# Finishing query tile 0 of the last two heads first, in a transformer block with dense experts on eight cores

### What is the reference?

```python
mod = (silu(c) @ wmod).reshape(4, 6, 1, -1)
sa, ca, ga, sb, cb, gb = (mod[:, i] for i in range(6))
ga = (2 * (ga >= 0) - 1) * maximum(abs(ga), 0.25)
gb = (2 * (gb >= 0) - 1) * maximum(abs(gb), 0.25)
h = layernorm(x) * (1 + ca) + sa
q, k, v = rope(h @ wq), rope(h @ wk), h @ wv      # 16 heads of 128
p = softmax(causal_mask(q @ k.T / 128))
x = x + ga * sum_over_heads((p @ v) @ wo)
h = layernorm(x) * (1 + cb) + sb
probs = softmax(h @ router_w.T)
rw, sel = top_k(probs, 8); rw = rw / sum(rw)
for e in range(32):                               # every expert, weight 0 if not chosen
    acc += (silu(h @ w_gate[e]) * (h @ w_up[e])) @ w_down[e] * w_e
x = x + gb * acc
```

### Which lines change?

- Heads 14 and 15 now both take query tile 0 first. TensorE scores head 15 early, ahead of head 13's product with the values, and goes on in the order tile 0 of both heads, then tile 1 of both; head 15's probabilities lie in buffers of their own.
- For these two heads GpSimd scales the probabilities by the inverse sums (`scale_last`); ScalarE did this before.
- The inverse deviation of the second norm is worked out by GpSimd as a power of -0.5; before it was a square root on ScalarE, with a table load, and a reciprocal on VectorE.
- The bounds of the gates take fewer VectorE instructions.
- The first expert steps are group 0 and group 1 of tile 0, then both of tile 1 (`ORDER`). The transpositions of hidden values begin at step 4 and the down products at step 5, two at a time until they have caught up.
- GpSimd starts on group 2's low parts after tile 1's tokens are ready (`h2lo_done`), and the matmuls on the idle tile around the norms go from 9, 3, 2 to 1, 2, 0.

```diff
...
+ORDER = [(g, t) for t in range(QT) for g in range(2)] + [(g, t) for g in range(2, GROUPS) for t in range(QT)]
 EPS = 1e-5
 SA, CA, GA, SB_, CB, GB = range(6)
 TILES = [1, 0]
 LAST_TILES = [0, 1]
-HV = 3
-UNFUSED = 2
+HV = 5
+UNFUSED = 3
+TURNS = {s: [s - 2] for s in range(6, STEPS + 2)}
+TURNS.update({4: [0, 1], 5: [2, 3]})
+DOWNS = {s: [s - 3] for s in range(7, STEPS + 3)}
+DOWNS.update({5: [0, 1], 6: [2, 3]})
 ERING = 4
...
 LATE = H - 3
-WARM_FIRST, WARM_TURN, WARM_NORM = 12, (2, 12), (9, 3, 2)
+WARM_FIRST, WARM_TURN, WARM_NORM = 12, (2, 12), (1, 2, 0)
+LASTS = [(m, t) for t in LAST_TILES for m in (H - 2, H - 1)]
...
-BK_LOGIT = 6
+BK_H2 = [[0, 5], [4, 6]]
+BK_LOGIT = 7
 BK_OUT = [7, 6]
 
...
+
+        def score_of(m, t):
+
+            if m == H - 1:
+                return PS[:, (BK_Q, BK_S[0])[t], 0:KEYS[t]]
+            return PS[:, BK_S[t], 0:KEYS[t]]
+
+        def prob_of(m, t):
+
+            if m == H - 1:
+                return prob[:, 0, KEYS[0]:2 * KEYS[0]] if t == 0 else cosx[:, 0:T]
+            return prob[:, t, 0:KEYS[t]]
+
+        def turned_of(m, t):
+
+            if m == H - 1:
+                return probT[:, 2:4, 0:P] if t == 0 else sinx[:, 0:T].rearrange("p (k q) -> p k q", q=P)
+            return probT[:, 0:KEYS[t] // P, t * P:(t + 1) * P]
...
                 pe.wait_ge(rotlo_done, m + 1)
                 for t in tiles(m):
-                    reach(pe, exped, place(m - 1, t))
-                    if t == 0:
-                        reach(pe, aolo_done, min(m - 1, LATE))
+                    if m < H - 1:
...
-            def attend_last(t):
-
-                g, j = divmod(H - 1, VG)
-                pe.wait_ge(pt_out, place(H - 1, t))
+            def attend_last(m, t):
+
+                g, j = divmod(m, VG)
+                pe.wait_ge(pt_out, place(m, t))
+                pe.wait_ge(aolo_done, H - 2)
+                if m == H - 2 and t == 0:
+                    pe.wait_ge(gates_kept, 1)
                 blocks = KEYS[t] // P
                 for k in range(blocks):
-                    last = nc.tensor.matmul(last_out[t], vals[:, g % 2, k, j * D:(j + 1) * D],
-                                            probT[:, k, t * P:(t + 1) * P], start=(k == 0), stop=(k == blocks - 1))
+                    last = nc.tensor.matmul(last_out[m, t], vals[:, g % 2, k, j * D:(j + 1) * D],
+                                            turned_of(m, t)[:, k, :], start=(k == 0), stop=(k == blocks - 1))
                 last.then_inc(pv_done, 1)
 
-            def project_last(t):
-                m, tok = H - 1, slice(t * P, (t + 1) * P)
-                pe.wait_ge(aolo_done, H + t)
-                pe.wait_ge(kept, 1)
-                pe.wait_ge(wlo_o, H)
+            def project_last(m, t):
+                tok = slice(t * P, (t + 1) * P)
+                pe.wait_ge(aolo_done, nth(m, t))
+                pe.wait_ge(wlo_o, m + 1)
+                if t > 0:
+                    pe.wait_ge(exped, place(H - 1, t))
 
                 mm3(last_y[t], ao_hi[:, m % 2, tok], ao_lo[:, m % 2, tok], o_hi[:, m % VG, :], o_lo[:, m % VG, :],
-                    t > 0, True, shared=True).then_inc(projected, 1)
+                    t > 0 and m == H - 2, m == H - 1, shared=True).then_inc(projected, 1)
 
             def project_o(m):
...
-            turn_prob(H - 1, LAST_TILES)
-            attend_last(0)
-            project_o(H - 2)
-            attend_last(1)
-            for t in LAST_TILES:
-                project_last(t)
+            turn_prob(H - 3, tiles(H - 3))
+            score(H - 2)
+            pe.wait_ge(ld_gates, 16)
+            pe.wait_ge(silu_c, 2)
+            pe.wait_ge(roped, H)
+            modulation_rows()
+            score(H - 1)
+            attend_v(H - 3)
+            turn_prob(H - 2, [0])
+            project_o(H - 4)
+            turn_prob(H - 2, [1])
+            attend_last(H - 2, 0)
+            project_o(H - 3)
+            turn_prob(H - 1, [0])
+            project_last(H - 2, 0)
+            attend_last(H - 1, 0)
+            attend_last(H - 2, 1)
+            project_last(H - 1, 0)
+            turn_prob(H - 1, [1])
+            project_last(H - 2, 1)
+            attend_last(H - 1, 1)
...
             pe.wait_ge(ld_router, 16)
             turn_h2(0)
-            keep_warm(WARM_NORM[1], BK_T[0])
+            keep_warm(WARM_NORM[1], BK_T[1])
             route(0)
-            keep_warm(WARM_NORM[2], BK_T[0])
-            gate_up(0, 0, between=lambda: turn_h2(1))
+            keep_warm(WARM_NORM[2], BK_T[1])
+            gate_up(0, 0)
             gate_up(0, 1)
+            gate_up(1, 0, between=lambda: turn_h2(1))
+            gate_up(1, 1)
             route(1)
-            for s in range(1, STEPS + 3):
+            for s in range(2, STEPS + 3):
                 if s < STEPS:
                     gate_up(s, 0)
                     gate_up(s, 1)
-                if 2 <= s < STEPS + 2:
-                    turn_hv(s - 2)
-                if s >= 3:
-                    if s == 3:
-                        pe.wait_ge(shifted, 1)
-                    down(s - 3)
+                for i in TURNS.get(s, []):
...
-            def last_high(t):
-                act.wait_ge(pv_done, H + t)
-                copy(ao_hi[:, (H - 1) % 2, t * P:(t + 1) * P], last_out[t]).then_inc(aohi_done, 1)
+            def last_high(m, t):
+                act.wait_ge(pv_done, nth(m, t))
+                act.wait_ge(projected, m - 1)
+                copy(ao_hi[:, m % 2, t * P:(t + 1) * P], last_out[m, t]).then_inc(aohi_done, 1)
 
             def out_high(m):
...
+            for t in tiles(H - 3):
+                pt_copy(H - 3, t)
+            rot_high(H - 1)
+            exp(H - 2, 0)
+            split_o(H - 1)
+            exp(H - 2, 1)
+            exp(H - 1, 0)
+            pt_copy(H - 2, 0)
+            out_high(H - 3)
+            pt_copy(H - 2, 1)
+            last_high(H - 2, 0)
+            exp(H - 1, 1)
             pt_copy(H - 1, 0)
-            out_high(H - 2)
+            last_high(H - 1, 0)
+            last_high(H - 2, 1)
             pt_copy(H - 1, 1)
-            last_high(0)
-            load_table(2, ACT.Sqrt)
-            last_high(1)
-
-
-            for t in range(QT):
+            last_high(H - 1, 1)
+
+
+            def tokens2(t):
                 tok = slice(t * P, (t + 1) * P)
-                deviation(3 + t, rstd2[:, t:t + 1], meanvar2[:, t, 1:2])
-                if t == 0:
-                    for turn in NORM_TURNS:
-                        split_expert(*turn)
-                else:
-                    load_table(3, ACT.Silu)
                 act.wait_ge(cols_ready, 4 * C)
                 act.wait_ge(h2_turned, t + 1)
                 shift_scale(h2_f[:, 1, tok], PS[:, BK_H2[t][1], 0:P], 2, 1).then_inc(h2_act, 1)
                 act.wait_ge(h2_act, t + 1)
                 act.wait_ge(h2_dve, t + 1)
                 copy(h2_hi[:, :, tok], h2_f[:, :, tok]).then_inc(h2hi_done, 1)
+
+            tokens2(0)
+            load_table(2, ACT.Silu)
+            split_expert(*NORM_TURNS[0])
...
                 if s == 0:
+                    split_expert(*NORM_TURNS[1])
+                if s == 1:
 
                     act.wait_ge(shifted, 1)
                     nc.scalar.activation(ex[:, :, :], logit[:, :, :], ACT.Silu).then_inc(ex_done, 1)
-                if s >= 2:
-                    hv_high(s - 2)
+                for i in TURNS.get(s, []):
+                    hv_high(i)
...
+
+                settle(nc.vector.tensor_scalar(gsign[:, :], g, 0.0, -0.5, ALU.is_ge, ALU.add))
+                nc.vector.scalar_tensor_tensor(gabs[:, :], gsign[:, :], 2.0, g, ALU.mult, ALU.mult).then_inc(gate_sized, 1)
+
+            def bound_gate(n):
+
+                dve.wait_ge(gate_sized, 1 + n)
+                nc.vector.scalar_tensor_tensor(gate[:, n, :], gabs[:, :], 0.25, gsign[:, :], ALU.max,
+                                               ALU.mult).then_inc(gate_ready, 1)
+                dve.wait_ge(gate_ready, 1 + n)
+
+            def times_gate(dst, src, n):
+                settle(nc.vector.scalar_tensor_tensor(dst, src, 2.0, gate[:, n, :], ALU.mult, ALU.mult))
+
+            def take_gates():
                 dve.wait_ge(rows_done, 1)
-                settle(nc.vector.tensor_copy(gate[:, :, :], PS[:, BK_ROWS, :].rearrange("p (n m) -> p n m", n=2)))
-
-            def bound_gate(n):
-
-                g = gate[:, n, :]
-                nc.vector.tensor_scalar(gsign[:, :], g, 0.0, 2.0, ALU.is_ge, ALU.mult)
-                settle(nc.vector.scalar_tensor_tensor(gabs[:, :], g, -1.0, g, ALU.mult, ALU.max))
-                settle(nc.vector.tensor_scalar(gabs[:, :], gabs[:, :], 0.25, None, ALU.max))
-                nc.vector.scalar_tensor_tensor(g, gsign[:, :], -1.0, gabs[:, :], ALU.add, ALU.mult).then_inc(gate_ready, 1)
-                dve.wait_ge(gate_ready, 1 + n)
+                size_gate(PS[:, BK_ROWS, 0:M])
```

(151 more changed lines are left out.)

67 lines of the change are left out of this document (33 added, 34 removed).

### What does the profiler show before the change?

How to read it: one execution, slowest core, us unless ns; L and a number is a source line. 1 busy time by engine, 2 the same in 40 slices (tenths; PEclk the granted TensorE clock), 3 DMA queues, 4 the chain that set the end, 5 groups by cost and what they waited for, 6 DMA issues and landing times.

```text
span 209.5 us, 3657 instructions; the slowest of 8 cores (206.4 to 209.5 us)
## 1 busy us (share of the span) xinstructions
PE 195.4 (93%) x1196; PEld 170.0 (81%) x1196; DVE 139.6 (67%) x325; ACT 140.2 (67%) x303; POOL 129.2 (62%) x80
## 2 busy tenths in 40 slices
PE   7299999989999999999999999987989999999993
PEld 2067778878898898789888899873979999999993
DVE  2569899766975677596668779578395535352654
ACT  3462677988798899768878978768346576574230
POOL 0056837898978999997679950007038877986000
PEclk9969999999999999999999999999699999999998
DMA  6999930899203006009400000000600663520001
GB/s 154 277 305 330 324 107 3 207 267 298 84 0 100 3 0 193 12 6 224 173 3 0 2 3 0 0 3 0 205 22 0 228 223 108 199 75 0 0 3 50
DMA packets 6498, 21.96 MB, mean 105 GB/s; under 512 B 848, under 2 KB 1360, under 8 KB 6480
## 3 DMA queue, kind: packets, MB, share of 16 engines
q1 hardware_dynamic: 6480, 21.73, 34.0%
HBM read 21.46 MB, written 0.26 MB: 104 GB/s over the span
## 4 chain that ended last, share of the span: by engine, by line
PE 53%; DVE 17%; POOL 12%; issue 8%; ACT 5%; DMA 4%; SPq 1%; DVEq 0%; ACTq 0%; POOLq 0%
PE PS L378 15%; PE PS L379 13%; PE PS L380 13%; POOL rot_lo L1117 4%; DMA id_f<-ident 4%; DVE sinx L902 3%; DVE sinx L901 3%; POOL rot_f L1144 3%; PE PS L455 3%; PE PS L579 3%; DVE o_lo L891 2%; PE PS L441 2%; POOL gu_lo L1117 2%; ACT prob L682 1%; POOL qk_lo L1117 1%
## 5 line engine op out<-in xcount | busy, mean ns | idle before, releaser
L1117 POOL TENSOR_TENSOR gu_lo<-raw_gu,gu_hi 128x768 fp32r<-128x768 f32 x16 | 29.5, 1860 | 23.5 <-ACT gu_hi L616 23.5
L1117 POOL TENSOR_TENSOR rot_lo<-rot_f,rot_hi 128x768 fp32r<-128x768 f32 x14 | 25.8, 1841 | 11.4 <-ACT rot_hi L616 11.4
L1144 POOL TENSOR_TENSOR rot_f<-cosx,sinx 128x768 f32<-128x768 f32 x14 | 28.0, 2000 | 3.8 <-DVE sinx L902 3.7
L1083 DVE SCALAR_TENSOR_TENSOR hv<-PS,w_tok,sil 128x96 f32<-128x96 f32 x56 | 13.9, 310 | 23.7 <-PE PS L380 23.7
L898 DVE TENSOR_TENSOR cosx<-PS,rope_sb 128x768 f32<-128x768 f32 x16 | 15.3, 957 | 18.4 <-PE PS L380 18.3
L682 ACT ACTIVATE prob<-PS,negmax 128x512 f32<-128x512 f32 (+1 forms) x32 | 18.3, 577 | 12.0 <-DVE negmax L909 11.9
L1117 POOL TENSOR_TENSOR qk_lo<-raw_qk,qk_hi 128x512 fp32r<-128x512 f32 x16 | 21.8, 1363 | 2.6 <-ACT qk_hi L616 2.5
L378 PE MATMUL PS<-h_hi,qk_hi 128*128 128x512 f32 (+1 forms) x64 | 22.1, 345 | 0.7 <-DVE sinx L902 0.4
L378 PE MATMUL PS<-gu_hi,h_hi 128*128 128x384 f32 x64 | 22.5, 352 | 0.1
L380 PE MATMUL PS<-gu_hi,h_lo 128*128 128x384 f32 x64 | 22.2, 346 | 0.0
L379 PE MATMUL PS<-gu_lo,h_hi 128*128 128x384 f32 x64 | 22.2, 346 | 0.0
(11 more groups left out here) (123 smaller groups left out, 564.8 us busy)
## 6 DMA issues: line engine op xcount, KB each, us to landing
raw_gu<-wgu SPq DMA_DIRECT2D x8, 768.0 KB, 6.8
raw_qk<-wqk SPq DMA_DIRECT2D x8, 512.0 KB, 4.8
raw_d<-wd SPq DMA_DIRECT2D x8, 384.0 KB, 6.0
raw_v<-wv SPq DMA_DIRECT2D x4, 512.0 KB, 9.8
raw_o<-wo SPq DMA_DIRECT2D x4, 512.0 KB, 10.1
wcols_sb<-wcols SPq DMA_DIRECT2D x2, 512.0 KB, 9.5
rope_sb<-rope SPq DMA_DIRECT2D x1, 768.0 KB, 10.8
xn<-x SPq DMA_DIRECT2D x2, 256.0 KB, 3.9
```

Of the source, the lines that this page charges most:

```text
L1083: last = nc.vector.scalar_tensor_tensor(hv[:, s % HV, cols], PS[:, BK_UP[s % 2], cols], w_tok[:, t, g * GE + e:g * GE + e + 1], sil[:, s % ...
L1117: return nc.gpsimd.tensor_tensor(dst, src, hi.bitcast(F32), ALU.subtract)
L1144: nc.gpsimd.tensor_tensor(rot_f[:, :], cosx[:, :], sinx[:, :], ALU.add).then_inc(rotated, 1)
```

### How fast was the old version?

| | |
|---|---|
| time, median of 3 runs | 210.78 us (210.28 to 211.22) |
| the profiled execution | 211.32 us, span of the slowest core (core 3) 209.5 us |
| spans of the eight cores | 206.4 to 209.5 us |
| granted TensorE clock, mean | 0.980 to 0.992 of full speed |
| PE busy | 195.4 us (93%) |
| weight loads / VectorE / ScalarE / GpSimd busy | 170.0 / 139.6 / 140.2 / 129.2 us |

### Faster or slower?

Slower: a run takes 2.4% more time than it did.

| | before | after |
|---|---|---|
| time, median | 210.78 us (210.28 to 211.77, 5 runs) | 216.11 us (5 runs: 215.37 to 216.43 in four, 231.2 in one) |
| ratio to before, 95% interval | | 1.0238 (1.0205 to 1.027): slower |
| the profiled execution, span of its slowest core | 211.32 us, 209.5 us (core 3) | 216.43 us, 214.6 us (core 4) |
| granted clock by core, mean | 0.980 to 0.992 | 0.966 to 0.984 |
| PE busy | 195.4 us | 196.2 us |

The run of 231.2 us was a slow one, with a granted clock of 0.81 to 0.93 on four cores, and like every slow run it is left out of the ratios.

A forecast was written before the change was run, and what follows sets the result against it. TensorE was taken to bound heads and expert steps, with only the passage between them shortenable. A gain of 5.8 - 1.3 - 0.8 = 3.7 us from 210.78 us gave 207.1 us, range 205.0 to 209.8.

The forecast's parts named there:

- tile 0's gate 2.7 us earlier: Passage from heads to expert steps: tile 0's gated output was expected near 137.3, where its gate started at 139.99.
- GpSimd now waits, which gives 1.3 us back: Tile 1's norm: 1.72 us against tile 0's 0.41 because GpSimd worked on a low part; its waiting now returns 1.3 us.
- The later steps keep what was won: Expert steps after the early ones: bound by TensorE, so they were claimed to keep the whole gain of 3.7 us.
- The upper bound of 5.8 us: Passage into the expert steps: 3.7 us from earlier tile 1 logits plus 2.1 us for one more step's 12 matmuls.
- the 3.7 us of the forecast: Whole kernel: net gain, 5.8 us less 1.3 for a fallen clock and 0.8 for holes in the heads.
- its logits 3.7 us earlier: End of tile 1's chain: logits near 147.0, where the router's product ended at 150.70, with one more step done.
- the 1.36 us assumed: Last heads: time of a 128x512 GpSimd operation, against ScalarE's scale at 0.61; four in a row open about 0.8 us of holes.
- The 1.3 us charged for it: Early expert steps: cost of a clock fallen because TensorE has fewer filler matmuls, about 1.3 us.
- The prediction's rival way to be slower: Head 15's tile 1 waits for GpSimd behind VectorE's list, early steps at half clock: 212.5 us; slower given 0.08.

### Why was the prediction wrong?

The forecast was 207.1 us, 3.7 us faster; measured were 216.11 us, ratio 1.0238 (1.0205 to 1.027), 5.3 us slower.

**The main cause is a wait for the wrong scaling.** The forecast put tile 0's gate 2.7 us earlier, which takes it that TensorE's transposition of head 15's tile 0 waits for its own scaled probabilities. As the change is written it waits for the scaling of tile 1 as well: `place(m - H + 2, t)` looks up the tile order of heads 0 and 1, which is the reverse of that of heads 14 and 15. On the profiled core tile 0's scaling ended at 133.78, tile 1's at 138.34, and TensorE started at 138.39, 1.97 us of idle time behind its last work. After the hole twelve products took 2.93 us, where 1.60 us is their time at a granted clock of 1.00, and the clock over the next 10 us was 0.83. All eight cores had the hole; on five the clock fell behind it, on three it stayed at 1.00. On these three, the router's product of tile 1 came 22.8 us behind the modulation rows (TensorE's products of c, in both kernels behind the scores of head 14), on the five 23.9 to 24.1 us, and before the change 20.5 on seven cores. With this threshold alone put right the ratio went from 1.0238 to 1.0074 (1.0043 to 1.0104): 1.64%, 3.5 us of the 5.0 that the ratio makes. Tile 0's gate then stood 9.9 us behind the modulation rows on every core (138.96 - 129.07 on core 2), where it stood at 11.9 before the change (139.99 - 128.11 on core 3) and 13.9 in the change (142.79 - 128.90 on core 4): 2.0 of the 2.7 us were there once the threshold was right. The line, `pe.wait_ge(scaled_last, place(m - H + 2, t))`, belongs to the change, though not to the part of the diff that is printed, and the forecast did not work its number out.

**"GpSimd now waits, which gives 1.3 us back": the collision was moved, not removed.** Tile 1's norm did fall from 1.72 to 0.42 us. But the low parts that GpSimd no longer makes then, it makes during the routing. There three operations of 64 columns took 1.35, 1.19 and 1.75 us, each until one of GpSimd's operations of 1.8 us ended; in the kernel before, only one operation of the routing met GpSimd (`picked`, 1.36 us). With GpSimd held back until the first weighing, two of them took 0.23 us each. The Trainium skill, page "SBUF — State Buffer", section "Who interferes with whom", states that a VectorE instruction with two inputs in SBUF contends with a GpSimd instruction that reads SBUF, and that the one issued second blocks until the first is through. The trace agrees: the stretched operations have both inputs in SBUF and end 0.07 to 0.08 us after GpSimd's, while `hv<-PS,sil`, with one input in PSUM, stayed at 0.56 us beside GpSimd.

**"The later steps keep what was won": the load of the weights was left out.** The chain is long. GpSimd's wait puts group 2's low parts at 153.13, where they stood at 142.68; their raw buffer is the next load's; group 2's down weights are issued behind that load at 157.20 (before: 146.95), and ScalarE, which takes its work in order, stood 4.8 us for them with the high parts of the hidden values behind. Routing and load are two limits in a row. The earlier load alone gained nothing (1.0296, 1.0233 to 1.0359), since it set GpSimd on VectorE's weighing, 2.52 us for 1.03. Holding GpSimd back alone gained nothing that can be told (1.0205, 1.0152 to 1.0257). With the threshold right, both together took the ratio from 1.0074 to 0.9999 (0.9962 to 1.0035), another 1.6 us. That ends the slowdown: 3.5 + 1.6 us against 5.0. How the 1.6 us divide is not settled: the threshold with GpSimd held back, without the early load, gave 1.0055 (1.0025 to 1.0085), which overlaps the intervals on both sides, and the threshold with the early load, GpSimd not held back, was not run. The traces show that holding GpSimd back brings the first transposition of hidden values 2.5 us earlier on every core, and that with the late load TensorE then waits up to 2.76 us for the next. With the threshold right, the late load cost time on the four cores where this wait was 2.45 us or more and the clock fell behind it (80.9 to 81.6 us from the modulation rows to the end, against 78.8 to 79.2 on the others, where it was 1.35 to 1.55 us).

**The upper bound of 5.8 us was too high.** With all three costs gone (threshold right, GpSimd held back, load early; below, the three edits) the kernel only equals the one before, so the 3.7 us of the forecast were not there even then. The traces show these parts:

- Tile 1 was not moved forward. Counted from the modulation rows, its norm starts at 17.0 us in the kernel with the three edits (147.01 - 130.04) and started at 16.9 us before (144.99 - 128.11). The forecast had its logits 3.7 us earlier. Its router's product began at 20.2 us (150.20 - 130.04) where it began at 21.9, 1.8 us earlier, of which 1.3 us are the shorter norm; the other seven cores had it at 20.5 before.
- The base was one core with a fallen clock. On core 3 the router's product of tile 1 began at 21.9 us from the modulation rows (150.03 - 128.11), on core 4 of the same run at 20.5 us (147.46 - 126.97). 1.4 us of the 3.7 were this one core's. From the modulation rows to the end core 3 took 81.4 us and the other seven 79.9; with the three edits the eight took 78.5 to 79.9.
- Routing starts later behind the logits: VectorE's order puts step 1's up product ahead, whose ScalarE input comes 1.1 us later. With that turned round the ratio was 0.9945 (0.9909 to 0.9982), 0.54% less, the intervals overlapping a little; TensorE's first transposition of hidden values came 0.65 us earlier.
- Four steps' hidden values have to be caught up in two turns, and TensorE waits 0.36, 0.93 and 0.92 us for VectorE in the expert steps with the three edits, and waited 1.01 us in the kernel before. How much of this is the grouping itself was not tried.

**Sizes.** GpSimd's scaling of 128x512 took 1.04 us and that of 128x256 0.61, less than the 1.36 us assumed, and with the threshold right no transposition waited for it; its inverse deviation took longer than ScalarE's and VectorE's together, 1.2 us from the end of the moments to the norm (144.34 to 145.56) where it was 0.6 (141.54 to 142.17). The clock was the other way round: over the first expert steps it was 1.00 in spite of the filler matmuls taken out, and it fell behind the two holes. The 1.3 us charged for it had no row behind them, and with the three edits the clock was 1.00 from the modulation rows through the early expert steps (core 4).

The prediction's rival way to be slower (head 15's tile 1 waits for GpSimd, its chain ends late, and the early steps run at half clock, 212.5 us) named the right place (head 15's tile 1 and GpSimd in front of TensorE), and was given 0.08; what makes it happen is a number in the program and not GpSimd's speed.

### What carries over to other kernels?

When a change alters an order, work out every semaphore threshold that is derived from that order, by hand, for each instruction; a threshold that is too high gives right results and shows only as a wait whose releaser has nothing to do with the data that is read. When a helper engine is moved off one critical operation, look at what it will run beside next, and at which loads wait for its buffers. Where two limits follow each other closely, removing either alone can show nothing, so remove them together before calling either harmless. Take the base of a sum from several cores, as one core's clock can hold over a microsecond.

### What was not expected of the hardware?

- A 64-column VectorE operation with both inputs in SBUF took 1.2 to 1.8 us beside GpSimd and 0.23 us without, so here its time was that of what was left of GpSimd's instruction (each ended 0.07 to 0.08 us after it).
- GpSimd's power of one column, 128x1, took 0.55 to 0.83 us, against 0.19 us for its addition of the same size.
- The same idle stretch of 1.97 us, ahead of the same small products, was followed by 0.83 to 0.85 of full clock over 10 us on five cores and by 1.00 on three. Without the stretch the same products kept 1.00 with a quarter of the time idle (5.85 us busy of 7.62, core 2 with the threshold right).
